# A conditioned S5 block on one core: ten one-column constants on GpSimd, two subtractions on DVE, new instruction orders

## The chip, the cores and the metric

The kernel runs on one core of a Trainium2 chip. The metric is the device time of one execution in microseconds. The core has five instruction queues that run side by side and meet only at semaphores: TensorE (PE), VectorE (DVE), ScalarE (ACT), GpSimd (POOL) and SyncE (SP, which here only issues DMAs).

## What is computed

Sixteen sequences of 256 steps with 256 features go through one block, everything in float32. A conditioning vector `t` per sequence gives scales, shifts and gates. Cut to what matters:

```python
mod = t @ Wm + bm                       # shift_a, scale_a, gate_a, shift_ff, scale_ff, gate_ff
y_mod = ln(y) * (1 + scale_a) + shift_a
# _s5: complex diagonal state space, 64 states
Lam_bar = exp(Lam * dt);  B_bar = ((Lam_bar - 1) / Lam)[:, None] * Bc
xs = associative_scan(x[t] = Lam_bar * x[t-1] + Bu[t])
a_y = 2 * real(xs @ Cc.T) + D_diag * u
y = y + gate_a * a_y
y_norm = ln(y) * (1 + scale_c) + shift_c          # scale_c, shift_c from t @ Wc + bc
y_mod = y_norm * (1 + scale_ff) + shift_ff
return y + gate_ff * (gelu(y_mod @ W1 + b1) @ W2 + b2)
```

## The kernel before

**Tiling.** Two sequences make a group (`GT` = 512 columns), eight groups make the run (`NG` = 8). Inside a group the features, the 128 real and imaginary state parts, or the 1024 hidden features (eight chunks of 128, `NF` = 8) lie on the partitions. A product in float32 quality is made of three passes of TensorE in a rounded format: every operand is split into a high part (a copy with rounding, `...h`) and a low part (the operand minus its high part, `...l`), and `split_product` sums low x high, high x low and high x high (L1056 to L1058). The weights B (`bt`), C (`ct`), W1 and W2 are split once, in the prologue; u, the state, v and h are split for every group.

**One group's way.** DVE takes the statistics of x (`stats_of_x`), GpSimd makes the reciprocal root (`rstd_of_x`) and normalises (`normalise_x`; the first two sequences are normalised on DVE), TensorE turns it (`turn_x`), ScalarE makes the high part of u and DVE the low one (`high_u`, `low_u`), TensorE sums the drive (`sum_drive`). ScalarE swaps real and imaginary halves (`swap_drive`), DVE rotates (`rotate_cos`, `rotate_sin`, `make_drive`), scans (`scan`) and rotates back (`back_cos`, `back_sin`, `make_state`), and splits the state (`high_state`, `low_state`). TensorE sums the states (`sum_states`), DVE adds the skip and the old y (`add_skip`, `make_y1`), TensorE turns y1 (`turn_y1`), then its statistics, its normalisation (`normalise_first_y1` on DVE for the first two sequences, `normalise_y1` on ScalarE for the others), `turn_yn`, `make_v`, `high_v`, `low_v`. Then eight times `f1` (W1), `gelu` twice on ScalarE (once into `h`, once rounded into `hh`), `low_h` on DVE, `f2` (W2), and `make_out`.

**Order.** Every engine's order is written out by hand: a list of calls for the prologue, then a loop over k that runs the stages of four groups interleaved. DVE, ScalarE and GpSimd execute their lists strictly in order, so whatever waits holds everything behind it. Each helper begins with the waits on the semaphores of what it needs.

**The prologue.** Two tables and one column of numbers have to be made before the first scan: dt = exp(log_step) and the magnitude exp(re * dt) with `pow` on GpSimd, the angles and their cosine and sine for 256 steps, and with them the scale k = (Lam_bar - 1) / Lam, which is folded into C. These are one-column instructions on `sc` (128 partitions x 1): `lr2`, `norm`, `inv` (1 / |Lam|^2), `il_r`, `il_i` (Lam times it), `il_rs`, `il_is` (with sign), `lb_r`, `lb_i` (Lam_bar - 1), `k_a`, `k_b`, `k_r`, `k_i`, and twice of them, L781 and `k_r2`. ScalarE's `c_tmp` needs L781's, DVE's `ct` (L788) needs `k_r2`. The step named `mag_made` is L743, `rest_b` is L710. GpSimd makes `btl` (L412), `ctl` (L421), the four `low_w1` (L377) and the four `low_w2` (L382); `w2` lies in the buffer of `h`, so the first `gelu` waits for all four `low_w2`. `keep_busy(k)` on TensorE is four products of zeros whose result nobody reads; they fill its waits.

The waits that matter later, in the helpers: `low_w2(c)` waits for ScalarE's `high_w2(c)`; `turn_y1` and `turn_x` follow `make_y1`; `stats_of_y1` follows `turn_y1`; `f1(g, 0)` waits for both `low_v` of its group; `sum_states` waits for `low_state`.

## Time and profile before

| | |
|---|---|
| Median of 3 runs | 262.05 us (261.84 to 262.38) |
| Profiled execution, its own time | 262.02 us |
| Its span | 260.2 us, 3904 instructions |
| TensorE busy | 250.7 us, 96% |
| DVE busy | 197.5 us, 76% |
| ScalarE busy | 178.7 us, 69% |
| GpSimd busy | 95.6 us, 37% |
| Mean granted TensorE clock | 0.974 of full speed |

Times in the profile run from the start of the span; the profiled execution's own time is 1.8 us longer than its span. A matmul's record is longer than its place in the queue, as the next one overlaps it: what counts is the distance between two starts. The same holds, by less, for short DVE instructions. The granted clock is the share of full speed that TensorE's clock had.

### The profile page before, as it was taken

What the parts mean: (1) busy time and instruction counts of PE and PEld (TensorE: products, weight loads), DVE (VectorE), ACT (ScalarE), POOL (GpSimd) and SP (SyncE); (2) the same over time, 40 slices, a digit from 0 to 9 for tenths busy, and PEclk for the clock granted to TensorE, in tenths of its full rate; (3) what the DMA queues carried; (4) which work ended last, traced back from release to release, by engine and by line L of the source; (5) the groups of instructions that cost most, each with busy time, mean ns of one, the idle gap of its engine ahead of it and who ended that gap; (6) DMA issues with size and microseconds to landing.
All of it is one profiled execution on the core that took longest, in us unless ns stands there. A gap on an engine that the chain in (4) does not pass through costs nothing.

```text
span 260.2 us, 3904 instructions
## 1 busy us (share of the span) xinstructions
PE 250.7 (96%) x1272; PEld 211.0 (81%) x1272; DVE 197.5 (76%) x472; ACT 178.7 (69%) x336; POOL 95.6 (37%) x138
## 2 busy tenths in 40 slices
PE   6898989999999999999999999999999999999994
PEld 5898866888888888888888888888888888887883
DVE  4999899899985989778986898598958784335222
ACT  2289287698758984888488857887589844866430
POOL 2368461977913190309230652147060006000000
PEclk9869599999999999999999999999999999999999
DMA  6999800060020002000100002000200020002002
GB/s 209 418 401 397 337 3 0 4 242 0 3 81 0 0 3 82 1 0 3 48 32 3 0 0 82 4 0 0 83 0 0 0 83 0 1 1 83 0 0 81
DMA packets 9332, 17.45 MB, mean 67 GB/s; under 512 B 864, under 2 KB 5088, under 8 KB 9184
## 3 DMA queue, kind: packets, MB, share of 16 engines
q1 hardware_dynamic: 8880, 16.78, 17.5%
q10 hardware_dynamic: 432, 0.43, 0.5%
q8 instruction: 10, 0.16, 0.3%
q14 instruction: 10, 0.08, 0.1%
HBM read 13.01 MB, written 4.19 MB: 66 GB/s over the span
## 4 chain that ended last, share of the span: by engine, by line
PE 86%; DVE 10%; DMA 1%; issue 1%; ACT 1%; POOL 0%; DVEq 0%; POOLq 0%
PE ps_h L1056 12%; PE ps_h L1058 11%; PE ps_ff L1056 11%; PE ps_h L1057 11%; PE ps_ff L1058 11%; PE ps_ff L1057 11%; PE ps_p L1056 3%; PE ps_p L1099 3%; PE ps_p L1058 3%; PE ps_p L1057 3%; PE ps_q L1148 2%; PE ps_q L1138 2%; DMA pk<-in_pk 1%; DVE stats_a L462 1%; DVE z L530 1%
## 5 line engine op out<-in xcount | busy, mean ns | idle before, releaser
L879 ACT ACTIVATE h<-ps_h,pk 128x512 f32<-128x512 f32 x64 | 44.4, 694 | 53.6 <-PE ps_h L1058 44.2
L609 DVE TENSOR_TENSOR hl<-h,hh 128x512 fp32r<-128x512 f32 x64 | 43.7, 689 | 28.1 <-ACT hh L880 27.3
L1056 PE MATMUL ps_h<-vh,w1l 128*128 128x512 f32 x128 | 51.9, 405 | 0.7 <-DVE vl L603 0.6
L1056 PE MATMUL ps_ff<-hh,w2l 128*128 128x512 f32 x128 | 51.2, 400 | 0.0
L1058 PE MATMUL ps_h<-vh,w1h 128*128 128x512 f32 x128 | 50.4, 394 | 0.0
L1058 PE MATMUL ps_ff<-hh,w2h 128*128 128x512 f32 x128 | 50.3, 393 | 0.0
L1057 PE MATMUL ps_h<-vl,w1h 128*128 128x512 f32 x128 | 50.2, 392 | 0.0
L1057 PE MATMUL ps_ff<-hl,w2h 128*128 128x512 f32 x128 | 49.9, 390 | 0.0
L880 ACT ACTIVATE hh<-ps_h,pk 128x512 fp32r<-128x512 f32 x64 | 44.1, 689 | 0.0
L1056 PEld LDWEIGHTS ps_h<-vh,w1l 128*128 128x128 f32 x128 | 24.1, 188 | 6.2 <-DVE vl L603 1.1
L1058 PEld LDWEIGHTS ps_ff<-hh,w2h 128*128 128x128 f32 x128 | 24.1, 188 | 5.6
L1058 PEld LDWEIGHTS ps_h<-vh,w1h 128*128 128x128 f32 x128 | 24.1, 188 | 5.6
L1057 PEld LDWEIGHTS ps_ff<-hl,w2h 128*128 128x128 f32 x128 | 24.1, 188 | 5.0
L1056 PEld LDWEIGHTS ps_ff<-hh,w2l 128*128 128x128 f32 x128 | 24.1, 188 | 4.6
L1057 PEld LDWEIGHTS ps_h<-vl,w1h 128*128 128x128 f32 x128 | 24.1, 188 | 4.3
L346 POOL TENSOR_SCALAR xn<-xs,neg_a,rstd_a 128x256 f32<-128x256 f32 x28 | 24.9, 896 | 0.8
L357 POOL TENSOR_TENSOR var_b<-mv_b,ln_eps 128x4 f32<-128x4 f32 x7 | 2.1, 299 | 62.1 <-DVE mv_b L584 62.1
L372 POOL TENSOR_SCALAR y<-y,gate_b 128x256 f32<-128x256 f32 x32 | 23.4, 744 | 0.0
L892 ACT ACTIVATE uh<-ps_p,mod 128x256 fp32r<-128x256 f32 x32 | 13.4, 475 | 11.1 <-PE ps_p L1099 6.5
L334 POOL TENSOR_TENSOR var_a<-mv_a,ln_eps 128x4 f32<-128x4 f32 x7 | 3.5, 499 | 46.3 <-DVE mv_a L467 46.3
L1159 PE MATMUL ps_h<-hh 128*128 128x512 f32 x52 | 17.5, 482 | 2.0 <-DVE hh L674 2.0
L904 ACT ACTIVATE skip<-ps_p,skip_shift,skip_scale 128x256 f32<-128x256 f32 x32 | 16.6, 586 | 0.1
(153 smaller groups left out, 467.0 us busy)
## 6 DMA issues: line engine op xcount, KB each, us to landing
y<-in_xt SPq DMA_DIRECT2D x8, 512.0 KB, 12.2
xs<-in_xr SPq DMA_DIRECT2D x7, 512.0 KB, 12.7
...
```

What stands on the lines that cost most here:

```text
L346: pool.tensor_scalar(xn[:, t, :], x_rows(s, j), neg_a[:, t:t + 1], rstd_a[:, t:t + 1], ALU.add, ALU.mult).then_inc(xn_made, 1)
L372: last = pool.tensor_scalar(y_cols(s, d), y_cols(s, d), of(gate_b2, d, s), 1.0, ALU.add, ALU.mult)
L609: dve.tensor_tensor(hl[:, f % HS, :], h[:, f % HS, :], hh[:, f % HS, :].bitcast(F32), ALU.subtract)\
L879: act.activation(h[:, f % HS, :], ps_h[:, f % 2, :], ACT.Gelu_apprx_tanh, bias=vec(V_B1 + f))
L880: act.activation(hh[:, f % HS, :], ps_h[:, f % 2, :], ACT.Gelu_apprx_tanh, bias=vec(V_B1 + f))\
L892: last = act.activation(uh[:, d, slot(s)], bank(ps_p, s, d), ACT.Copy, scale=of(mod, SCALE_A + d, s))
L904: last = act.activation(skip[:, d, slot(s)], bank(ps_p, s, d), ACT.Identity, scale=of(skip_scale, d, s), bias=of(skip_shift, d, s))
L1056: pe.matmul(dst, wl, ah, start=start, stop=False)
L1057: pe.matmul(dst, wh, al, start=False, stop=False)
L1058: return pe.matmul(dst, wh, ah, start=False, stop=stop)
L1099: last = pe.transpose(bank(ps_p, s, d)[:, j * P:(j + 1) * P], xn[:, tile_of(i, j), d * P:(d + 1) * P], ident[:, :])
L1159: pe.matmul(ps_h[:, 1, :], hh[:, 0, 0:P], hh[:, 0, :], start=True, stop=True)
```

## The change

Ten constants go from DVE to GpSimd, each with a semaphore of its own: `il_r`, `il_i`, `il_rs`, `il_is`, `k_b`, `k_i`, `k_a`, L781's, `k_r`, `k_r2`. DVE keeps `lr2`, `norm`, the reciprocal, `lb_r` and `lb_i`. `btl` and `ctl` go from GpSimd to DVE. GpSimd makes `low_w1(1)` directly behind `low_w1(0)`, `low_w1(2)` and `low_w2(0)` behind `make_modulation`, `low_w2(3)` behind `low_w2(2)`, and `low_w1(3)` after `normalise_x(2, 1)`; `add_last_bias` is called one loop later. ScalarE rounds the weights in other places. All five loops' orders are new; TensorE's loop now ends with `sum_drive(k, 1)` and begins with `f1(k - 3, 6)`, which is the same work cut at another point, and `keep_busy(11)` and `(12)` are gone. The helpers themselves stay as they are. The diff, cut to its core (GpSimd, the prologues of DVE, ScalarE and TensorE, the loops of DVE and TensorE):

```diff
@@ @block.gpsimd
             rstd_of_x(0)
-            pool.wait_ge(b_high, 1)
-            pool.tensor_tensor(btl[:, :, :], bt[:, :, :], bth[:, :, :].bitcast(F32), ALU.subtract).then_inc(b_low, 1)
-            rstd_of_x(1)
             pool.wait_ge(re_dt_made, 1)
             pool.tensor_tensor(sc[:, 4:5], e_base[:, :], sc[:, 3:4], ALU.pow).then_inc(mag_raised, 1)
+            rstd_of_x(1)
+            pool.wait_ge(inverse_made, 1)
+            pool.tensor_tensor(sc[:, 18:19], vec(V_LR), sc[:, 17:18], ALU.mult).then_inc(inv_r_made, 1)
+            pool.wait_ge(inverse_made, 1)
+            pool.tensor_tensor(sc[:, 19:20], vec(V_LI), sc[:, 17:18], ALU.mult).then_inc(inv_i_made, 1)
             low_w1(0)
+            low_w1(1)
...
+            pool.wait_ge(lb_r_made, 1)
+            pool.wait_ge(inv_i_made, 1)
+            pool.tensor_tensor(sc[:, 25:26], sc[:, 22:23], sc[:, 19:20], ALU.mult).then_inc(k_b_made, 1)
             rstd_of_x(2)
+            pool.wait_ge(lb_i_made, 1)
+            pool.wait_ge(k_b_made, 1)
+            pool.wait_ge(inv_r_signed, 1)
+            pool.tensor_scalar(sc[:, 27:28], sc[:, 23:24], sc[:, 20:21], sc[:, 25:26], ALU.mult, ALU.subtract)\
+                .then_inc(k_i_made, 1)
...
+            pool.tensor_scalar(sc[:, 29:30], sc[:, 27:28], -2.0, None, ALU.mult).then_inc(k_i2_made, 1)
...
             normalise_x(1, 0)
+            pool.wait_ge(k_r_made, 1)
+            pool.tensor_scalar(sc[:, 28:29], sc[:, 26:27], sign[:, :], 2.0, ALU.mult, ALU.mult).then_inc(k_r2_made, 1)
             normalise_x(1, 1)
-            pool.wait_ge(c_high, 1)
-            pool.tensor_tensor(ctl[:, :], ct[:, :], cth[:, :].bitcast(F32), ALU.subtract).then_inc(c_low, 1)
-            low_w1(1)
+            make_modulation()
+            low_w1(2)
             low_w2(0)
-            make_modulation()
+            rstd_of_y1(0)
             low_w2(1)
-            rstd_of_y1(0)
+            rstd_of_y1(1)
             low_w2(2)
-            rstd_of_y1(1)
             low_w2(3)
             rstd_of_x(3)
             normalise_x(2, 0)
             normalise_x(2, 1)
-            low_w1(2)
             low_w1(3)
-            add_last_bias(0, 0)
             rstd_of_y1(2)
-            add_last_bias(0, 1)
-            for k in range(3, NG + 2):
-                add_last_bias(k - 2, 0)
+            for k in range(3, NG + 3):
                 rstd_of_x(k + 1)
+                add_last_bias(k - 3, 0)
+                add_last_bias(k - 3, 1)
                 normalise_x(k, 0)
-                add_last_bias(k - 2, 1)
                 normalise_x(k, 1)
                 rstd_of_y1(k)
@@ @block.vector
+            after('norm')
+            dve.reciprocal(c(17), c(16)).then_inc(inverse_made, 1)
+            after('mag_rest')
+            dve.wait_ge(mag_raised, 1)
+            dve.tensor_tensor(c(12), c(4), c(13), ALU.mult).then_inc(mag_made, 1)
             after('tu')
             step('tw2', dve.tensor_scalar(turn_w[:, :], turns[:, :], ROUND_TO_1, -ROUND_TO_1, ALU.add, ALU.add))
-            make_gate()
-            normalise_first_x(1)
-            make_shift()
             after('tw2')
             dve.tensor_tensor(turn_f[:, :], turns[:, :], turn_w[:, :], ALU.subtract).then_inc(turns_made, 1)
+            dve.wait_ge(b_high, 1)
+            dve.tensor_tensor(btl[:, :, :], bt[:, :, :], bth[:, :, :].bitcast(F32), ALU.subtract).then_inc(b_low, 1)
...
+            low_u(0, 0)
+            low_u(0, 1)
             after('gate')
             step('gate_d', dve.tensor_tensor(gate_d[:, :, :], mod[:, GATE_A:SHIFT_F, :], pk[:,
                 V_DD:V_DD + ND].unsqueeze(2).to_broadcast([P, ND, NB]), ALU.mult))
-            low_u(0, 0)
             stats_of_x(1, 0)
...
+            stats_of_x(1, 1)
...
+            dve.wait_ge(cos_made, 1)
+            dve.wait_ge(mag_made, 1)
+            dve.tensor_scalar(c(22), cos_t[:, 1:2], c(12), -1.0, ALU.mult, ALU.add).then_inc(lb_r_made, 1)
+            rotate_sin(0)
+            rotate_cos(0, 0)
+            rotate_cos(0, 1)
...
             scan(1)
             back_sin(0)
-            after('k_r2')
+            dve.wait_ge(k_r2_made, 1)
             dve.wait_ge(c_tmp_made, 1)
...
             low_state(0)
             make_state(1)
+            dve.wait_ge(c_high, 1)
+            dve.tensor_tensor(ctl[:, :], ct[:, :], cth[:, :].bitcast(F32), ALU.subtract).then_inc(c_low, 1)
             high_state(1)
+            low_state(1)
             add_skip(0, 0)
-            low_state(1)
...
             make_drive(2)
+            scan(2)
             low_v(0, 0)
-            scan(2)
             low_v(0, 1)
...
             for k in range(3, NG + 3):
+                low_u(k - 1, 0)
+                stats_of_y1(k - 2, 0)
+                low_h(k - 3, 1)
+                stats_of_x(k, 0)
+                low_u(k - 1, 1)
+                low_h(k - 3, 2)
                 rotate_cos(k - 1, 0)
-                add_skip(k - 1, 1)
+                stats_of_y1(k - 2, 1)
                 low_h(k - 3, 3)
...
@@ @block.scalar
-            act.preload_act_table(ACT.Sin)
             act.wait_ge(bt_loaded, 16)
             act.activation(bth[:, :, :], bt[:, :, :], ACT.Copy).then_inc(b_high, 1)
+            act.preload_act_table(ACT.Sin)
+            high_w1(0)
...
+            act.preload_act_table(ACT.Gelu_apprx_tanh)
             swap_scanned(0)
...
             swap_scanned(1)
+            high_w1(2)
...
             high_w2(0)
-            high_w2(1)
-            act.preload_act_table(ACT.Gelu_apprx_tanh)
             high_u(1, 0)
-            high_w2(2)
             high_u(1, 1)
             make_skip(1, 0)
-            high_w2(3)
+            high_w2(1)
             make_skip(1, 1)
+            high_w2(2)
             swap_drive(1, 0)
             swap_drive(1, 1)
             make_v(0, 0)
+            high_w2(3)
+            make_v(0, 1)
             high_v(0, 0)
-            make_v(0, 1)
             high_v(0, 1)
-            high_w1(2)
             swap_scanned(2)
...
@@ @block.tensor
             turn_x(1, 0)
+            keep_busy(7)
             turn_y1(0, 0)
             turn_x(1, 1)
+            keep_busy(8)
             turn_y1(0, 1)
-            keep_busy(7)
             sum_drive(1, 0)
-            keep_busy(8)
             sum_drive(1, 1)
             turn_yn(0, 0)
+            turn_yn(0, 1)
             keep_busy(9)
-            turn_yn(0, 1)
             keep_busy(10)
-            keep_busy(11)
-            keep_busy(12)
             f1(0, 0)
...
+            for k in range(3, NG + 3):
+                f1(k - 3, 6)
+                f2(k - 3, 2)
+                f1(k - 3, 7)
+                f2(k - 3, 3)
...
                 sum_states(k - 1, 0)
                 sum_states(k - 1, 1)
                 f1(k - 2, 0)
                 f1(k - 2, 1)
                 turn_x(k, 0)
                 turn_y1(k - 1, 0)
-                turn_y1(k - 1, 1)
                 f1(k - 2, 2)
                 turn_x(k, 1)
+                f2(k - 2, 0)
                 f1(k - 2, 3)
-                f2(k - 2, 0)
-                f2(k - 2, 1)
                 f1(k - 2, 4)
                 sum_drive(k, 0)
+                turn_y1(k - 1, 1)
+                f2(k - 2, 1)
+                f1(k - 2, 5)
                 sum_drive(k, 1)
```

## Rows read from the trace of the kernel before

**Rows 1.** The page's busy time and share of the span, by engine

```profile
PE 250.7 (96%) x1272; PEld 211.0 (81%) x1272; DVE 197.5 (76%) x472; ACT 178.7 (69%) x336; POOL 95.6 (37%) x138
```

**Rows 2.** TensorE's waits: us in total, times, longest

```profile
PE ps_p L1056 <- DVE state_l L561: 1.2, 1, 1.2
...
PE ps_h L1056 <- DVE vl L603: 0.6, 1, 0.6
```

**Rows 3.** TensorE's timeline: start us, us, instruction, output<-inputs

```profile
42.83 0.50 PE L1056 MATMUL ps_h<-vh,w1l 128*128 128x512 f32 x1 [0.63 <-DVE vl L603]
...
98.47 0.28 PE L1056 MATMUL ps_p<-state_h,ctl 128*128 128x256 f32 x1
...
126.09 0.28 PE L1056 MATMUL ps_p<-state_h,ctl 128*128 128x256 f32 x1
...
256.13 0.40 PE L1058 MATMUL ps_ff<-hh,w2h 128*128 128x512 f32 x1
```

**Rows 4.** DVE's timeline, the long ones of the prologue and `ct`

```profile
7.00 0.69 DVE L710 SCALAR_TENSOR_TENSOR sc<-sc 128x1 f32<-128x1 f32 x1
...
13.77 0.54 DVE L743 TENSOR_TENSOR sc<-sc 128x1 f32<-128x1 f32 x1
...
21.47 0.61 DVE L788 SCALAR_TENSOR_TENSOR ct<-cab,sc,c_tmp 128x256 f32<-128x256 f32 x1
...
22.68 0.83 DVE L556 CAST state_h<-state 128x256 fp32r<-128x256 f32 x1
23.43 1.49 DVE L541 TENSOR_TENSOR back_s<-z_sw,sin_t 128x256 f32<-128x256 f32 x1
24.84 1.51 DVE L561 TENSOR_TENSOR state_l<-state,state_h 128x256 fp32r<-128x256 f32 x1
```

**Rows 5.** DVE's timeline, a constant and a 128x256 tensor-tensor

```profile
17.64 0.15 DVE L768 TENSOR_TENSOR sc<-sc 128x1 f32<-128x1 f32 x1
...
19.99 0.42 DVE L522 TENSOR_TENSOR drive<-rot_c,rot_s 128x256 f32<-128x256 f32 x1
```

**Rows 6.** GpSimd's timeline from 17.8 to 26.1 us

```profile
17.85 3.96 POOL L346 TENSOR_SCALAR xn<-xs,neg_a,rstd_a 128x256 f32<-128x256 f32 x4
...
23.32 1.32 POOL L377 TENSOR_TENSOR w1l<-w,w1h 128x512 fp32r<-128x512 f32 x1
24.60 1.47 POOL L382 TENSOR_TENSOR w2l<-h,w2h 128x512 fp32r<-128x512 f32 x1
```

**Rows 7.** DVE's timeline, the last stretch before `f1(0, 0)`

```profile
35.28 0.33 DVE L588 TENSOR_TENSOR var_b<-mv_b,ln_eps 128x2 f32<-128x2 f32 x1
35.53 0.47 DVE L507 SCALAR_TENSOR_TENSOR rot_c<-ps_p,bd,cos_t 128x256 f32<-128x256 f32 x1
...
39.76 0.69 DVE L522 TENSOR_TENSOR drive<-rot_c,rot_s 128x512 f32<-128x512 f32 x1
...
40.97 1.22 DVE L530 TENSOR_TENSOR_SCAN z<-decay,drive 128x512 f32<-128x512 f32 x1
```

**Rows 8.** ScalarE's timeline from 33.7 to 38.9 us

```profile
33.76 0.64 ACT L965 ACTIVATE w2h<-h 128x512 fp32r<-128x512 f32 x1
...
37.99 1.02 ACT L946 ACTIVATE v<-ps_q,shift_v,scale_v 128x256 f32<-128x256 f32 x2
```

**Rows 9.** Stretches: length, busy us by engine (instructions), granted clock, DMA share, GB/s

```profile
24.00:28.00 4.00, 2.77 (x17) 2.52 (x16) 3.97 (x7) 1.76 (x2) 2.08 (x2) 0.62 1.05 400
28.00:32.00 4.00, 4.00 (x20) 3.93 (x20) 3.09 (x8) 1.36 (x3) 3.16 (x7) 0.53 0.89 344
32.00:36.00 4.00, 3.52 (x22) 2.82 (x21) 3.86 (x15) 3.21 (x7) 2.31 (x3) 1.00 0.02 8
```

**Rows 10.** TensorE's timeline, `keep_busy(3)` and `(7)`

```profile
14.64 1.91 PE L1159 MATMUL ps_h<-hh 128*128 128x512 f32 x4
...
32.29 1.17 PE L1159 MATMUL ps_h<-hh 128*128 128x512 f32 x4
```

**Rows 11.** DVE's timeline, `low_u(1, 0)` and the wait before it

```profile
31.48 0.88 DVE L486 SCALAR_TENSOR_TENSOR ul<-ps_p,mod,uh 128x256 fp32r<-128x256 f32 x2 [0.78 <-ACT uh L892]
```

More of the change, by code:

```diff
@@ L677, in _ @@
             step('rest', dve.tensor_scalar(c(1), vec(V_LS), E_REST, 1.0, ALU.mult, ALU.add))
-            step('lr2', dve.tensor_tensor(c(15), lr, lr, ALU.mult))
-            after('lr2')
-            step('norm', dve.scalar_tensor_tensor(out=c(16), in0=li, scalar=li, in1=c(15), op0=ALU.mult, op1=ALU.add))
-            after('norm')
-            step('inv', dve.reciprocal(c(17), c(16)))
             dve.wait_ge(dt_raised, 1)
@@ L699, in _ @@
             after('turn')
+            step('rest_a', dve.scalar_tensor_tensor(out=c(8), in0=c(7), scalar=-TWO_PI_A, in1=c(5), op0=ALU.mult,
+                op1=ALU.add))
+            dve.wait_ge(re_dt_made, 1)
+            step('mag_rest', dve.tensor_scalar(c(13), c(3), E_REST, 1.0, ALU.mult, ALU.add))
+            stats_of_x(0, 0)
+            after('turn')
             dve.wait_ge(pool_consts, 1)
             step('tf', dve.tensor_scalar(turn_f[:, :], steps[:, :], c(7), None, ALU.mult))
-            after('turn')
-            step('rest_a', dve.scalar_tensor_tensor(out=c(8), in0=c(7), scalar=-TWO_PI_A, in1=c(5), op0=ALU.mult,
-                op1=ALU.add))
-            after('dt')
-            dve.tensor_tensor(c(3), lr, c(2), ALU.mult).then_inc(re_dt_made, 1)
-            after('tf')
-            step('tw', dve.tensor_scalar(turn_w[:, :], turn_f[:, :], ROUND_TO_1, -ROUND_TO_1, ALU.add, ALU.add))
             after('rest_a')
@@ L747, in _ @@
                 .then_inc(skip_made, 1)
-            low_u(0, 1)
-            stats_of_x(1, 1)
-            after('il_i')
-            step('il_is', dve.tensor_tensor(c(21), c(19), sign[:, :], ALU.mult))
+            dve.wait_ge(cos_made, 1)
[4 more added lines that the diff above has]
+            rotate_cos(0, 1)
             dve.wait_ge(sin_made, 1)
             dve.wait_ge(mag_made, 1)
-            step('lb_i', dve.tensor_tensor(c(23), sin_t[:, 1:2], c(12), ALU.mult))
-            rotate_cos(0, 0)
-            after('lb_i', 'il_is')
-            step('k_a', dve.tensor_tensor(c(24), c(23), c(21), ALU.mult))
-            dve.wait_ge(cos_made, 1)
-            dve.wait_ge(mag_made, 1)
-            step('lb_r', dve.tensor_scalar(c(22), cos_t[:, 1:2], c(12), -1.0, ALU.mult, ALU.add))
-            rotate_sin(0)
+            dve.tensor_tensor(c(23), sin_t[:, 1:2], c(12), ALU.mult).then_inc(lb_i_made, 1)
+            make_drive(0)
+            rotate_sin(1)
+            scan(0)
+            make_drive(1)
+            back_cos(0)
             after('gate_d')
@@ L765, in _ @@
                 .then_inc(skip_made, 1)
-            make_drive(0)
-            after('lb_r')
-            step('k_b', dve.tensor_tensor(c(25), c(22), c(19), ALU.mult))
-            after('k_a')
-            step('k_r', dve.scalar_tensor_tensor(out=c(26), in0=c(22), scalar=c(18), in1=c(24), op0=ALU.mult,
-                op1=ALU.add))
-            scan(0)
-            after('k_b', 'il_rs')
-            step('k_i', dve.scalar_tensor_tensor(out=c(27), in0=c(23), scalar=c(20), in1=c(25), op0=ALU.mult,
-                op1=ALU.subtract))
-            rotate_cos(0, 1)
-            rotate_sin(1)
-            back_cos(0)
-            make_drive(1)
-            after('k_i')
-            dve.tensor_scalar(c(29), c(27), -2.0, None, ALU.mult).then_inc(k_i2_made, 1)
-            after('k_r')
-            step('k_r2', dve.tensor_scalar(c(28), c(26), sign[:, :], 2.0, ALU.mult, ALU.mult))
             scan(1)
             back_sin(0)
-            after('k_r2')
+            dve.wait_ge(k_r2_made, 1)
             dve.wait_ge(c_tmp_made, 1)
@@ L857, in _ @@
                 make_y1(k - 1, 0)
+                add_skip(k - 1, 1)
                 make_y1(k - 1, 1)
                 low_h(k - 2, 0)
[L860 to L866 removed]
         @block.scalar
@@ L1039, in _ @@
                 gelu(k - 2, 0)
+                high_u(k, 0)
                 gelu(k - 2, 1)
-                high_u(k, 0)
                 gelu(k - 2, 2)
```

171 lines of the change are left out of this document (82 added, 89 removed).

## The prediction

> **What bounds the kernel now.** I read the page's busy line first: TensorE is busy for 250.7 of 260.2 us [rows 1]. TensorE's waits then show that it hardly waits at all: 1.2 us for the low part of the first state and 0.6 us for `vl`, both before its first product with W1 [rows 2]. Its timeline says the rest: `f1(0, 0)` starts at 42.83 us, the last product starts at 256.13, and from one first `sum_states` of a group to the next (98.47 to 126.09 and so on) it is 27.6 us with no gap [rows 3]. So the time is: start of `f1(0, 0)`, plus 213.3 us of TensorE work that the change leaves as it is, plus some 4 us for the last outputs. The eight dummy products that go (`keep_busy(11)`, `(12)`) only filled a wait. The question is when `low_v(0, 1)` ends on DVE. DVE runs almost without a gap from 3.95 to 42.78 us, so I add up its work, its blocked time and its idle time there.
>
> The reader should see one more thing in DVE's timeline: instructions that take far longer than their kind. `state_h` took 0.83 us, `back_s` 1.49 and `state_l` 1.51, where a 128x256 tensor-tensor takes 0.42 [rows 4, 5]. The second ends 0.28 us after GpSimd's `w1l` (23.32 to 24.64) ends, the third 0.28 us after `w2l` (24.60 to 26.07) [rows 6]. A GpSimd subtraction with two SBUF inputs holds up a DVE instruction with two SBUF inputs until it is over; the two then take turns. DVE work with an input in PSUM, and bn_stats, ran through such subtractions at its usual length. Blocked in this way before: 0.54 + 1.07 + 1.09 us there, 0.54 at `rest_b`, 0.39 at `mag_made`, 0.17 at `var_b` [rows 4, 7], 3.8 us in all.
>
> **The constants.** Ten one-column instructions leave DVE: `k_b` is 0.15 us long and takes 0.07 of the queue, as the next starts behind it at 17.71; those with two operations take up to 0.13. I count 0.85 us for the ten. Two subtractions come: `btl` and `ctl`, 128x256, 0.33 us each by the place of `drive` in the queue (0.42 long, the next starts 0.33 later) [rows 5]. Work: -0.2 us. I keep -0.5 to +0.1 as bounds.
>
> **The start.** Four of the constants used to fill DVE's wait for the first power on GpSimd. Now the chain `dt`, `angle`, `turn_up`, `turn`, `rest_a` runs with nothing between, and a dependent one-column step starts only when the one before is over, 0.18 us instead of 0.07. `stats_of_x(0, 0)` starts at about 5.5 instead of 4.87: +0.6 us (0.3 to 0.9).
>
> **Blocks after the change.** The subtractions have new places; I place each by its own releaser.
> `low_w1(0)` and `low_w1(1)` now follow each other at about 12 to 14.8 us, and meet either `btl` (if GpSimd is first) or `gate_d` (if DVE is): about 1.0 us either way.
> At 22.7 to 26.3 there is none: -2.7 us, the gain of the change.
> `low_w2(1)` waits for ScalarE's `high_w2(1)`, which now follows `high_u(1, 1)` and `make_skip(1, 0)`: 0.9 + 0.63 us after `uh` is ready, GpSimd starts [rows 8]. DVE needs 0.8 + 1.06 us from the same moment to the tiny `var_b` of `stats_of_y1(0, 1)`. It falls into the subtraction, about 0.9 us (0 to 1.2), where it cost 0.17 before [rows 7].
> `low_w2(3)` waits for `high_w2(3)`, now behind `make_v(0, 0)`. From the start T of `rotate_cos(1, 0)` (35.53 before), ScalarE swaps twice and starts `make_v(0, 0)` at T+2.46 [rows 8]; with 0.9 and 0.6 us for that and the high part, GpSimd starts at T+4.05 and stays for 1.28. DVE's `make_drive(2)` is due at T+4.23 [rows 7] and waits till T+5.35: 1.0 us (0 to 1.3), nothing there before.
> Sum: 1.0 + 0.9 + 1.0 = 2.9 against 3.8 before: -0.9 us.
>
> **The wait for `ct`.** `ct` now needs `k_r2` from GpSimd. `lb_r` comes out at 17.2; behind it GpSimd has `k_b`, `rstd_of_x(2)` (1.6 us), four constants and both halves of `normalise_x(1, 0)`, and each waits its turn behind DVE's two-input work: `xn` took 0.99 us apiece in such a stretch (four in 3.96) [rows 6]. That puts `k_r2` at about 22.4. DVE would be ready at about 21.5, as before [rows 4]: +0.9 us (0.2 to 1.5). All of DVE's scan and state work queues behind this wait.
>
> **The middle.** `low_state(1)` ends near 26, two microseconds sooner, yet the lead shrinks in TensorE's queue. The granted clock was 0.62 and 0.53 from 24 to 32 us and 1.00 after it [rows 9]: most of this stretch ran at 1.2 GHz, after a TensorE with only sixteen-column products and a wait. `keep_busy(7)` now stands between `turn_x(1, 0)` and `turn_y1(0, 0)`. Four such products took 1.91 us at the low level and 1.17 us at the high one [rows 10]. So `turn_y1(0, 0)` ends near 32, and DVE, which waited 0.8 us for `uh` already before [rows 11], waits 0.8 for it again, 0.9 for the turned y1, and 0.3 for the first sum of states: +1.0 us against before (-0.2 to 1.5).
>
> `scan(2)` now directly follows `make_drive(2)`, which it needs: +0.1 us. `low_v(0, 0)` and `(0, 1)` both stand before `f1` in either order.
>
> **After 42.8 us** I walked one group through the new orders with the durations of before. ScalarE gets `gelu(k, 7)` 0.3 us after `f2(k, 3)`, then the swap, `back_sin`, state and its low part, and arrives within 0.3 us of `sum_states`, as before; GpSimd's one-input work in that stretch ends some 2 us earlier now. `turn_y1(k, 1)` later costs nothing, as its statistics come 8 us before `gelu(k, 6)`. Nothing is charged (0 to 0.3 us a group if that cover is gone). The tail is unchanged.
>
> **Sum.** -0.2 + 0.6 - 0.9 + 0.9 + 1.0 + 0.1 = +1.5 us. The profiled execution took 262.02 us, as good as the median of 262.05. 262.02 + 1.5 = 263.5 us.
>
> **A rule weighed.** GpSimd's four `xn` (17.85 to 21.81, one input each) did not lengthen DVE's two-input work beside them (`drive` at 19.99 took 0.42); only GpSimd's own became longer [rows 5, 6]. The Trainium skill says otherwise (SBUF — State Buffer, Who interferes with whom): whichever of the two starts first holds the shared port pair for the whole instruction, and it makes no exception for a one-input GpSimd operation. For the subtractions the trace agrees with it (above). By the rule `normalise_x(1, 1)`, now beside DVE's `ct` and state work, would hold that up too.
>
> **Rivals.**
> A, the forecast, 263.5, chance 0.42 (262.9 to 264.5).
> B, the clock. TensorE now has dense state sums from about 25.6 us on, an idle stretch shorter than the one before 26.50. If the clock is back at 2.4 GHz by the time of `keep_busy(7)`, at about 29 us, its four products take 0.7 us less (1.17 against 1.91 long [rows 10]) and the waits of the middle shrink with them: -1.4, so 262.1 us. Against it: from 28 to 32 us the clock of before stayed low under TensorE work without a gap [rows 9]. 0.20.
> C, ends faster: the subtractions miss DVE's two-input work. The margins are 0.2 us at `make_drive(2)` and 0.3 at `var_b`; `low_w2(1)` that is over before `var_b`, or `low_w2(3)` that comes before the last `rotate_sin`'s end and fits beside `rotate_cos(1, 1)`, gives back 0.9 + 1.0, and a `k_r2` in time 0.7: 263.5 - 2.6 = 260.9 us. It decides from one block missed and `k_r2` in time on. 0.28.
> D, worse: one-input GpSimd work blocks as well (the two `xn` of `normalise_x(1, 1)`, 1.2 us), or the low clock outlasts 32 us, or the loop stalls by 0.2 us in each of seven groups: each about +1.3, so 264.8 us. 0.10. By the skill's rule above the sum would be this case's.
>
> **Chances.** A measurement here tells 0.2% (0.52 us) from no change: bounds 261.53 and 262.57. Slower: nearly all of A (0.40), a fifth of B (0.04), D (0.10) = 0.54. Same: 0.02 of A, 0.13 of B, 0.03 of C = 0.18. Faster: 0.25 of C and 0.03 of B = 0.28. The range reaches from C's price to A's upper bound: 260.7 to 264.7; A's own is 262.9 to 264.5.
>
> **What would show it.** Right: `f1(0, 0)` at 44.0 to 44.8 us and no gap after it; DVE idle ahead of `ct` on GpSimd's `k_r2`; a `make_drive(2)` of some 1.7 us beside `w2l`; a `var_b` of about 1 us; `turn_y1(0, 0)` behind four slow dummy products; no long `back_s`. Wrong: `make_drive(2)` at 0.7 us (C); a granted clock of 1.00 from 28 us on (B); a group longer than 27.7 us or new waits of TensorE after `f1(0, 0)` (D). The forecast fails most easily by the blocks, whose price depends on tenths of a microsecond.

## The result, and the profile after

| | before | after |
|---|---|---|
| Median | 262.22 us (261.84 to 262.92, 4 runs) | 265.86 us (265.35 to 267.84, 4 runs) |
| Profiled execution, its own time | 262.02 us | 265.35 us |
| Its span | 260.2 us | 263.5 us |
| `f1(0, 0)` starts at | 42.83 us [rows 3] | 44.66 us |
| From there to the end of the span | 217.4 us | 218.8 us |

The changed kernel is slower: ratio 1.015, 95% interval 1.0093 to 1.0206. The sign was the forecast one, but 265.86 us lies outside the range of 260.7 to 264.7. The table splits the loss of the profiled execution: 1.8 us ahead of `f1(0, 0)`, 1.4 us behind it, where I had put nothing. Of all executions below one is left out of its kernel's ratio as a slow one: 267.00 us, of the changed kernel with the dummies back and `high_w2(3)` early, whose other nine have a median of 262.87.

The page's busy line, and TensorE's waits (us in total, times, longest):

```profile
PE 250.1 (95%) x1264; PEld 210.0 (80%) x1264; DVE 199.4 (76%) x464; ACT 180.3 (68%) x337; POOL 105.5 (40%) x146
```

```profile
PE ps_h L1066 <- DVE vl L636: 2.7, 1, 2.7
...
PE ps_p L1066 <- DVE ctl L810: 1.9, 1, 1.9
```

TensorE has eight products fewer and is busy for about as long. Its wait before `f1(0, 0)` was 0.6 us and is 2.7; the one before the first state sum was 1.2 and is 1.9 [rows 2].

TensorE's timeline:

```profile
26.78 0.58 PE L1066 MATMUL ps_p<-state_h,ctl 128*128 128x256 f32 x1 [1.93 <-DVE ctl L810]
...
30.30 1.45 PE L1169 MATMUL ps_h<-hh 128*128 128x512 f32 x4
31.59 0.60 PE L1148 MATMUL ps_q<-ident,y 128*128 128x128 f32 x4
...
39.90 2.08 PE L1169 MATMUL ps_h<-hh 128*128 128x512 f32 x8
44.66 0.80 PE L1066 MATMUL ps_h<-vh,w1l 128*128 128x512 f32 x1 [2.68 <-DVE vl L636]
45.25 0.63 PE L1067 MATMUL ps_h<-vl,w1h 128*128 128x512 f32 x1
...
47.81 0.47 PE L1067 MATMUL ps_h<-vl,w1h 128*128 128x512 f32 x1
48.12 0.39 PE L1068 MATMUL ps_h<-vh,w1h 128*128 128x512 f32 x1
```

The eight dummies (`keep_busy(9)`, `(10)`) end at 41.98 us, then TensorE stands still for 2.68 us. From 44.66 to 47.81 seven products take 3.15 us, 0.43 from start to start past the first; from 48.12 on it is 0.23. Seven at 0.23 are 1.6 us, so 1.5 us are lost there. The stretches (columns as in [rows 9]; the granted clock is the third number from the right) say why:

```profile
24.00:28.00 4.00, 2.07 (x10) 1.96 (x10) 3.97 (x12) 2.76 (x6) 1.24 (x2) 0.51 1.05 400
28.00:32.00 4.00, 4.00 (x20) 3.60 (x20) 3.02 (x8) 0.84 (x2) 3.52 (x8) 0.64 0.91 349
...
40.00:44.00 4.00, 1.98 (x10) 1.30 (x8) 3.93 (x6) 2.79 (x6) 1.30 (x1) 1.00 0.00 0
44.00:48.00 4.00, 3.34 (x8) 2.67 (x9) 3.83 (x11) 1.08 (x3) 0.38 (x2) 0.57 0.00 0
```

The clock is low for most of the time from 24 to 32 us, as before [rows 9], and again from 44 to 48 us, just when the first real W1 products run.

DVE's timeline:

```profile
7.59 0.75 DVE L495 BATCH_NORM_STATS2 stats_a<-xs 128x6 f32<-128x256 f32 x2 [0.61 <-DMA xs<-in_xr]
...
12.42 1.50 DVE L765 TENSOR_TENSOR btl<-bt,bth 128x256 fp32r<-128x256 f32 x1
...
23.55 0.76 DVE L801 SCALAR_TENSOR_TENSOR ct<-cab,sc,c_tmp 128x256 f32<-128x256 f32 x1 [1.56 <-POOL sc L456]
24.23 0.41 DVE L581 TENSOR_TENSOR state<-back_c,back_s 128x256 f32<-128x256 f32 x1
24.57 0.41 DVE L568 TENSOR_TENSOR back_c<-z,cos_t 128x256 f32<-128x256 f32 x1
...
25.31 0.41 DVE L574 TENSOR_TENSOR back_s<-z_sw,sin_t 128x256 f32<-128x256 f32 x1
25.64 0.41 DVE L594 TENSOR_TENSOR state_l<-state,state_h 128x256 fp32r<-128x256 f32 x1
...
26.96 0.43 DVE L594 TENSOR_TENSOR state_l<-state,state_h 128x256 fp32r<-128x256 f32 x1
...
31.56 0.88 DVE L519 SCALAR_TENSOR_TENSOR ul<-ps_p,mod,uh 128x256 fp32r<-128x256 f32 x2 [0.64 <-ACT uh L900]
...
35.39 0.92 DVE L621 TENSOR_TENSOR var_b<-mv_b,ln_eps 128x2 f32<-128x2 f32 x1
...
40.46 1.70 DVE L555 TENSOR_TENSOR drive<-rot_c,rot_s 128x512 f32<-128x512 f32 x1
```

`back_s` and `state_l`, 1.49 and 1.51 us long before [rows 4], take 0.41; `var_b` went from 0.33 to 0.92 and the last `drive` from 0.69 to 1.70 [rows 7]; `ct` starts 2.08 us later [rows 4]. At 6.98 us DVE stood still for 0.61 us until the DMA of `xs` had landed, a wait that DVE didn't have before.

GpSimd's timeline:

```profile
12.04 0.18 POOL L429 TENSOR_TENSOR sc<-pk,sc 128x1 f32<-128x1 f32 x1
12.18 2.88 POOL L389 TENSOR_TENSOR w1l<-w,w1h 128x512 fp32r<-128x512 f32 x2
...
19.57 1.16 POOL L443 TENSOR_SCALAR sc<-sc 128x1 f32<-128x1 f32 x1
20.70 0.32 POOL L447 TENSOR_TENSOR sc<-sc 128x1 f32<-128x1 f32 x1
21.00 0.69 POOL L449 TENSOR_SCALAR sc<-sc 128x1 f32<-128x1 f32 x1
21.67 0.54 POOL L452 TENSOR_SCALAR sc<-sc 128x1 f32<-128x1 f32 x1
22.19 1.09 POOL L358 TENSOR_SCALAR xn<-xs,neg_a,rstd_a 128x256 f32<-128x256 f32 x2
23.26 0.26 POOL L456 TENSOR_SCALAR sc<-sc,sign 128x1 f32<-128x1 f32 x1
23.49 1.75 POOL L358 TENSOR_SCALAR xn<-xs,neg_a,rstd_a 128x256 f32<-128x256 f32 x2
...
40.31 1.30 POOL L394 TENSOR_TENSOR w2l<-h,w2h 128x512 fp32r<-128x512 f32 x1 [1.96 <-ACT w2h L973]
```

A one-column constant takes 0.18 us at 12.04 and the last one, with two operations, 0.26 at 23.26, when DVE stood waiting for it. But the four from 19.57 on took 2.6 us together, while DVE scanned and rotated.

### The profile page after: what moved, and what is told of

The parts are those of the page before. It is cut to its first block, busy times and chain, and to the rows that moved or that the text cites. A ratio compares the mean times of both kernels' runs of the same rounds, so it can differ in the third digit from the quotient of the medians.

```text
span 263.5 us, 3893 instructions
## 1 busy us (share of the span) xinstructions
PE 250.1 (95%) x1264; PEld 210.0 (80%) x1264; DVE 199.4 (76%) x464; ACT 180.3 (68%) x337; POOL 105.5 (40%) x146
## 4 chain that ended last, share of the span: by engine, by line
PE 83%; DVE 7%; POOL 3%; issue 3%; DMA 2%; SPq 0%; ACT 0%; DVEq 0%; POOLq 0%
PE ps_h L1066 12%; PE ps_h L1068 11%; PE ps_h L1067 11%; PE ps_ff L1066 11%; PE ps_ff L1068 11%; PE ps_ff L1067 11%; PE ps_p L1066 3%; PE ps_p L1068 3%; PE ps_p L1067 3%; PE ps_p L1109 2%; PE ps_q L1158 2%; PE ps_q L1148 2%; DMA xs<-in_xr 2%; POOL w1l L389 1%; DVE drive L555 1%
## 5 line engine op out<-in xcount | busy, mean ns | idle before, releaser
L1066 PE MATMUL ps_ff<-hh,w2l 128*128 128x512 f32 x128 | 52.1, 407 | 0.0
L1067 PE MATMUL ps_h<-vl,w1h 128*128 128x512 f32 x128 | 50.9, 398 | 0.0
L369 POOL TENSOR_TENSOR var_b<-mv_b,ln_eps 128x4 f32<-128x4 f32 x7 | 3.8, 549 | 97.1 <-DVE mv_b L617 97.1
L384 POOL TENSOR_SCALAR y<-y,gate_b 128x256 f32<-128x256 f32 x32 | 27.5, 874 | 0.0
L358 POOL TENSOR_SCALAR xn<-xs,neg_a,rstd_a 128x256 f32<-128x256 f32 x28 | 27.2, 981 | 0.1
L1169 PE MATMUL ps_h<-hh 128*128 128x512 f32 x44 | 15.3, 497 | 2.0 <-DVE hh L707 2.0
L603 DVE SCALAR_TENSOR_TENSOR y<-ps_p,mod,y 128x256 f32<-128x256 f32 x32 | 14.0, 478 | 3.7 <-PE ps_p L1068 3.5
```

Source lines behind the costliest of these rows:

```text
L358: pool.tensor_scalar(xn[:, t, :], x_rows(s, j), neg_a[:, t:t + 1], rstd_a[:, t:t + 1], ALU.add, ALU.mult).then_inc(xn_made, 1)
L384: last = pool.tensor_scalar(y_cols(s, d), y_cols(s, d), of(gate_b2, d, s), 1.0, ALU.add, ALU.mult)
L603: last = dve.scalar_tensor_tensor(out=y_cols(s, d), in0=bank(ps_p, s, d), scalar=of(mod, GATE_A + d, s), in1=y_cols(s, d), op0=ALU.mult, o ...
L1066: pe.matmul(dst, wl, ah, start=start, stop=False)
L1067: pe.matmul(dst, wh, al, start=False, stop=False)
L1169: pe.matmul(ps_h[:, 1, :], hh[:, 0, 0:P], hh[:, 0, :], start=True, stop=True)
```

## The experiments

My theory after the result was that the changed kernel loses at five places, (a) the pause before `f1(0, 0)`, which brings the clock down under real work, (b) `low_w2(3)` beside `make_drive(2)`, (c) the dummies in front of `turn_y1`, (d) the wait of `ct`, (e) `ctl` on DVE. The main rival for (a): the dummies only filled a wait, and the slow products come from something else in the new orders. The kernels of one group ran on one chip beside the kernel before, whose median was 262.06 us in the first, 262.05 in the second and 261.97 in the third. The last three columns are of each kernel's profiled execution, the wait being TensorE's ahead of `f1(0, 0)`. A profiled execution can lie up to 1.5 us from its kernel's median (262.67 against 263.92 us, 261.92 against 260.46), and the difference of two kernels' ratios is uncertain by about 1 us either way. Group 2 ran on another chip than groups 1 and 3.

| group | kernel | median, us | ratio, 95% | `f1(0, 0)` | wait | from there to the end |
|---|---|---|---|---|---|---|
| 1 | changed, again | 266.21 | 1.0151 (1.0132 to 1.0170) | 44.92 | 2.67 | 218.9 |
| 1 | changed, dummies back | 264.09 | 1.0091 (1.0059 to 1.0124) | 44.11 | 0.85 | 217.6 |
| 1 | changed, `high_w2(3)` early | 264.07 | 1.0072 (1.0051 to 1.0093) | 44.34 | 0 | 218.3 |
| 1 | before, without the dummies | 263.72 | 1.0060 (1.0045 to 1.0075) | 42.71 | 2.46 | 219.4 |
| 2 | dummies back, `k_r2` ahead | 263.92 | 1.0067 (1.0039 to 1.0095) | 43.23 | 0.85 | 217.7 |
| 2 | dummies back, `high_w2(3)` early | 263.10 | 1.0040 (1.0021 to 1.0059) | 42.96 | 0 | 217.5 |
| 2 | before, two low parts later | 260.46 | 0.9932 (0.9901 to 0.9963) | 42.69 | 0.62 | 217.4 |
| 2 | changed, all repairs | 262.24 | 0.9996 (0.9974 to 1.0018) | 41.64 | 0 | 217.6 |
| 3 | dummies back, (7) and (8) too | 263.00 | 1.0050 (1.0033 to 1.0068) | 43.56 | 0.85 | 217.6 |
| 3 | dummies back, `ctl` on GpSimd | 264.86 | 1.0109 (1.0082 to 1.0136) | 44.88 | 0.86 | 217.6 |
| 3 | before, all low parts later | 260.41 | 0.9937 (0.9924 to 0.9950) | 40.44 | 1.34 | 217.5 |
| 3 | dummies back, constants on DVE | 264.22 | 1.0076 (1.0053 to 1.0099) | 44.74 | 0.86 | 217.6 |

The last column is the firmest: 217.4 to 217.7 us in nine kernels with either loop order, and more in the four executions (the changed kernel's first one is the fourth) whose clock was low under the first real products, from the start or from 1.5 us after it.

### The changed kernel again

> The changed kernel as it is, on the chip of the next three runs, as their measure. Its profile showed f1(0, 0) at 44.66 us instead of 42.83, TensorE idle for 2.7 us before it, and a low granted clock from 44.4 to 47.8 us that the kernel before doesn't have. Expected again: about 3.6 us over the kernel before, f1(0, 0) near 44.7, and one low stretch or two right after it.

It repeats the loss: 4.15 us by the medians. The granted clock was 0.63 from 44 to 48 us. Its way to `f1(0, 0)` was another than in the first profile: `ct` started 0.78 us earlier (22.77 us), but then DVE waited 1.15 us for the first state sums (0.31 in the first profile), and `y<-y,skip` took 1.58 us beside GpSimd's `w1l` and `w2l` (0.68 in the first profile).

### The dummies back in the changed kernel

```diff
             keep_busy(10)
+            keep_busy(11)
+            keep_busy(12)
             f1(0, 0)
```

> The changed kernel with the eight dummy products keep_busy(11) and (12) put back before f1(0, 0). Clock theory: the wait of 2.7 us after the last dummy product let the clock fall just as the real work starts; in the profile seven or eight 512-column products took 0.43 instead of 0.23 us, 1.6 us in all. With the filler the wait is 0.8 us, the clock stays, f1(0, 0) still starts near 44.7, and the time falls by 1.6 us or more (to about 2 us over the kernel before). Rival, that the order of the first group after f1(0, 0) costs the time: no change from the changed kernel, within 0.3 us.

TensorE's timeline:

```profile
39.34 3.92 PE L1169 MATMUL ps_h<-hh 128*128 128x512 f32 x16
44.11 0.51 PE L1066 MATMUL ps_h<-vh,w1l 128*128 128x512 f32 x1 [0.85 <-DVE vl L636]
44.45 0.40 PE L1067 MATMUL ps_h<-vl,w1h 128*128 128x512 f32 x1
```

2.1 us of the 4.15 come back. 1.3 us of it lies behind `f1(0, 0)` (218.9 against 217.6 us): its products are at 0.23 us from the first one on. The other 0.8 us is an earlier `f1(0, 0)` (44.11 against 44.92), and the dummies can't make its input `vl` earlier: the execution with them did not have the 1.58 us `y` and waited 0.31 us for the state sums, both well ahead of the dummies. So the dummies are worth 1.3 us in this pair of profiles.

### The dummies gone from the kernel before

```diff
             keep_busy(10)
-            keep_busy(11)
-            keep_busy(12)
             f1(0, 0)
```

> The kernel before without keep_busy(11) and (12), nothing else. Clock theory: TensorE then idles for about 2.5 us before f1(0, 0) instead of 0.6, the granted clock falls near 43 us, and the time rises by 1.6 us with f1(0, 0) unmoved at 42.8. Rival, that the filler only fills: no change (within 0.3 us).

TensorE's timeline and the stretch from 44 to 48 us:

```profile
39.08 1.17 PE L1159 MATMUL ps_h<-hh 128*128 128x512 f32 x4
42.71 0.50 PE L1056 MATMUL ps_h<-vh,w1l 128*128 128x512 f32 x1 [2.46 <-DVE vl L603]
43.05 0.39 PE L1057 MATMUL ps_h<-vl,w1h 128*128 128x512 f32 x1
...
44.61 0.63 PE L1057 MATMUL ps_h<-vl,w1h 128*128 128x512 f32 x1
```

```profile
44.00:48.00 4.00, 4.00 (x12) 3.15 (x11) 3.79 (x8) 2.29 (x4) 3.52 (x4) 0.57 0.00 0
```

This is the run that decides (a). `f1(0, 0)` doesn't move (42.71 against 42.83 us), no order is new, and the time rises by 1.66 us. The first products still run at the high level; from 44.20 us on they follow each other at 0.43 instead of 0.23 us, up to 47.6. The Trainium skill (TensorE: Matmul & The Clock Gate, HAM oscillation — how this bites in real kernels) tells of a kernel in which TensorE waits for a DMA in every round, is throttled for it and starts the next round at the low level. The trace agrees in that the low level follows the pause; it differs in that here the first six products behind the pause still ran at the high one. One thing stays open: only the profiled execution shows where the clock was low. Two of the other three had a mean granted clock of 0.980, as high as the highest of the kernel before beside them (0.972 to 0.980), and took 263.63 and 263.67 us all the same.

### The high part of W2's last quarter made early

```diff
             high_w2(2)
+            high_w2(3)
             swap_drive(1, 0)
             swap_drive(1, 1)
             make_v(0, 0)
-            high_w2(3)
             make_v(0, 1)
```

Without the dummies back:

> The changed kernel with high_w2(3) before swap_drive(1, 0), so that GpSimd's low_w2(3) starts near 38.4 instead of 40.3 us. Block theory: make_drive(2) takes 0.7 instead of 1.7 us, rotate_sin(2) is held up by 0.3 us instead, f1(0, 0) starts 0.5 to 0.9 us earlier, the wait of TensorE shrinks to some 1.9 us; the time falls by 0.7 us, and by 1.6 more if the shorter wait keeps the clock up. Rival, that the block is hidden by ScalarE's make_v and high_v: make_drive(2) gets short but f1(0, 0) stays at 44.6.

With them:

> The changed kernel with the earlier high_w2(3) and with keep_busy(11) and (12) back. If the earlier subtraction gained 2.1 us by itself and the filler 2.0 by itself, and both gained through the clock, together they don't add: low_w2(3) is worth only its block, 0.7 to 0.9 us, on top of the filler: 263.3 us. Rival, that the two are independent: 262.0 us, the time of the kernel before.

DVE's and TensorE's timelines of the second:

```profile
39.77 0.69 DVE L555 TENSOR_TENSOR drive<-rot_c,rot_s 128x512 f32<-128x512 f32 x1
```

```profile
39.12 3.90 PE L1169 MATMUL ps_h<-hh 128*128 128x512 f32 x16
42.96 0.50 PE L1066 MATMUL ps_h<-vh,w1l 128*128 128x512 f32 x1
```

`drive` is back at 0.69 us and the time falls by 1.0 us against the dummies alone (263.10 against 264.09): the block at `make_drive(2)` cost what its length says, as far as these intervals can tell. Without the dummies the move gave 2.1 us by the medians (264.07 against 266.21), so that the two repairs, 2.1 us each alone, give 3.1 together and not 4.2. In the profile without the dummies back the clock was already down before 40 us (0.89 from 36 to 40, 0.50 from 40 to 44), so that eight dummies took 3.76 us, no pause was left ahead of `f1(0, 0)`, and the first real products still ran at the low level.

### The last constant ahead of `normalise_x(1, 0)`

```diff
-            normalise_x(1, 0)
             pool.wait_ge(k_r_made, 1)
             pool.tensor_scalar(sc[:, 28:29], sc[:, 26:27], sign[:, :], 2.0, ALU.mult, ALU.mult).then_inc(k_r2_made, 1)
+            normalise_x(1, 0)
             normalise_x(1, 1)
```

> The changed kernel with keep_busy(11) and (12) back, and with k_r2 on GpSimd ahead of normalise_x(1, 0) instead of behind it. Measure: the filled kernel, 264.1 us, ct at 23.4. Theory of the ct wait: ct starts 0.9 to 1.1 us earlier and the wait before it falls from 2.1 to about 1.1 us; as the states and y1 follow directly, about 0.8 us of it arrives at f1(0, 0): 263.3 us. Rival, that TensorE's low clock and dummy products in the middle take the lead away, as the forecast said of the earlier lead: f1(0, 0) moves by less than 0.3 us, 264.0 us.

By the profiles the theory held: DVE's wait fell from 2.13 to 1.17 us, `ct` started at 22.43 instead of 23.42 us and `f1(0, 0)` at 43.23 instead of 44.11. What is left of the wait is the lateness of the constants before. By the medians it did not: 263.92 against 264.09 us is no difference that these intervals can tell. The profiled execution was the fastest of eight (262.67 to 265.11 us), and why the gain doesn't reach the median stays open.

### The ten constants back on DVE

```diff
+            step('k_i', dve.scalar_tensor_tensor(out=c(27), in0=c(23), scalar=c(20), in1=c(25), op0=ALU.mult,
+                op1=ALU.subtract))
...
-            dve.wait_ge(k_r2_made, 1)
+            after('k_r2')
             dve.wait_ge(c_tmp_made, 1)
```

> The changed kernel with the filler back (264.09 us) and the ten constants back on DVE, between the same large operations as before the change or near them. Theory: that they went to GpSimd didn't shorten the path: DVE has 0.85 us more work, but the wait of ct for the last constant (2.1 us with the filler, 1.6 us without) goes, of which the low clock behind it takes some back: 263.0 to 263.5 us. Rival: the wait only stood where DVE would have waited for TensorE and ScalarE anyway, so that only the added work shows: 264.9 us.

DVE's timeline:

```profile
13.66 0.42 DVE L741 TENSOR_TENSOR btl<-bt,bth 128x256 fp32r<-128x256 f32 x1
...
23.05 0.41 DVE L547 TENSOR_TENSOR back_s<-z_sw,sin_t 128x256 f32<-128x256 f32 x1
23.39 0.61 DVE L795 SCALAR_TENSOR_TENSOR ct<-cab,sc,c_tmp 128x256 f32<-128x256 f32 x1
```

No wait is left, and yet `ct` starts at 23.39 us, where the run with only the dummies back starts it at 23.42 behind a wait of 2.13: the wait's place is filled, by the added work and by a list that was already late (`btl` starts at 13.66 us here and at 11.84 there). Of these 1.8 us, 0.98 were a wait of DVE for the DMA of `xs`, which the other execution doesn't have, so the two profiles don't compare cleanly. By the medians it is 264.22 against 264.09 us: neither expectation held. Moving the ten constants neither gains nor loses more than the 1 us that can be told.

### `ctl` back on GpSimd

```diff
             normalise_x(1, 1)
+            pool.wait_ge(c_high, 1)
+            pool.tensor_tensor(ctl[:, :], ct[:, :], cth[:, :].bitcast(F32), ALU.subtract).then_inc(c_low, 1)
             make_modulation()
...
             make_state(1)
-            dve.wait_ge(c_high, 1)
-            dve.tensor_tensor(ctl[:, :], ct[:, :], cth[:, :].bitcast(F32), ALU.subtract).then_inc(c_low, 1)
             high_state(1)
```

> The changed kernel with the filler back (264.09 us) and one of the two subtractions back on GpSimd: ctl is made there behind normalise_x(1, 1), as before the change. Theory: DVE gets back 0.33 us of work (its 0.41 us instruction), but nothing that TensorE waits for comes earlier, since GpSimd's ctl takes 0.7 us and stands in turns with DVE's two-input operations; 263.8 to 264.3 us. Rival: the wait of sum_states for ctl (1.9 us) is the path, and the move to DVE made it, so that taking it back gives about the whole of that wait: 262.5 us.

264.86 us: above what either side expected, and not better, so (e) falls. TensorE then waits for `state_l` instead of `ctl`, 1.7 us, and `back_s` took 0.93 us beside GpSimd's `ctl`. `f1(0, 0)` starts 0.77 us later than with only the dummies back (44.88 against 44.11), and 0.60 us of that is again a wait for the DMA of `xs`. What TensorE waits for here is the lateness of DVE's whole list.

### `keep_busy(7)` and `(8)` behind `turn_y1(0, 1)`

```diff
-            keep_busy(7)
             turn_y1(0, 0)
             turn_x(1, 1)
-            keep_busy(8)
             turn_y1(0, 1)
+            keep_busy(7)
             sum_drive(1, 0)
+            keep_busy(8)
             sum_drive(1, 1)
```

> The changed kernel with the filler keep_busy(11), (12) back (264.09 us, ratio 1.0091) and with keep_busy(7) and (8) moved back to where the kernel before has them, behind turn_y1(0, 1). Theory (the middle of the prediction): the four slow dummies, 1.45 to 2.05 us at the low clock, stood in front of turn_y1(0, 0) and made everything behind it late; without them f1(0, 0) starts 0.5 to 1.0 us earlier, 263.1 to 263.6 us. Rival: the dummies only filled a wait for make_y1 and for the residual of the first group, and f1 doesn't move: 264.1 us. Second rival: they are what brings the clock back at 32 us; without them it comes back later, the middle gets longer by some 1 us: 265 us.

263.00 against 264.09 us is 1.1 us by the medians, and `f1(0, 0)` starts 0.55 us earlier in the profiles (43.56 against 44.11). The theory's price held; the clock was back at 32 us all the same (granted clock 1.00 from 32 to 36 us). Its mechanism isn't shown. In the profile with only the dummies back `keep_busy(7)` took 1.17 us, which is its length at the high level, and from `state_h` of the second sequence to the second `var_b` DVE needed 8.46 us with (7) and (8) ahead and 8.48 without. DVE's timeline, with only the dummies back and then in this run:

```profile
34.98 0.78 DVE L621 TENSOR_TENSOR var_b<-mv_b,ln_eps 128x2 f32<-128x2 f32 x1
```

```profile
34.88 0.33 DVE L621 TENSOR_TENSOR var_b<-mv_b,ln_eps 128x2 f32<-128x2 f32 x1
```

0.45 of the 0.55 us is a shorter block at this `var_b`: without the dummies ScalarE's `high_w2(1)` came 0.62 us earlier, and GpSimd's `low_w2(1)` with it (33.89 instead of 34.46 us). The rest is there before the state sums.

### All repairs in the changed kernel

Dummies back, `k_r2` ahead, (7) and (8) back, `low_w1(2)` behind `normalise_x(2, 0)`, and all of `high_w2` early:

```diff
             high_w2(0)
+            high_w2(1)
+            high_w2(2)
+            high_w2(3)
             high_u(1, 0)
...
             make_modulation()
-            low_w1(2)
             low_w2(0)
-            rstd_of_y1(0)
             low_w2(1)
+            rstd_of_y1(0)
             rstd_of_y1(1)
```

> The changed kernel with every found cost mended: keep_busy(11) and (12) back, keep_busy(7) and (8) where they were before, k_r2 ahead of normalise_x(1, 0), all four high_w2 in ScalarE's wait before high_u(1, 0), low_w2(0) and (1) directly behind make_modulation, (2) and (3) behind rstd_of_y1(1), low_w1(2) behind normalise_x(2, 0). If the blocks, the ct wait, the dummy products and the clock are the whole difference, the sum is 44.7 - 0.9 (ct) - 0.8 (var_b) - 0.8 (make_drive) - 0.5 (dummy products) = 41.7 us for f1(0, 0), 1.1 us earlier than in the kernel before: 261.0 us. Rival, that something in the new orders after f1(0, 0) costs as well: f1(0, 0) at 41.7 us but a time over 261.8 us.

262.24 us, level with the kernel before, and the rival's answer by the medians. `f1(0, 0)` starts at 41.64 us, as the theory had it, when the sixteen dummies end, and behind it the profile shows 217.6 us, nothing new; this execution took 261.06 us, where the theory said 261.0. But it was the second fastest of ten (260.88 to 263.17 us). Where the others spend the 1.2 us that the median is longer no profile shows. The three repairs with a price by medians, 2.1 + 1.0 + 1.1, add up to the 4.15 us that were lost, but each is uncertain by about 1 us, the first two don't simply add (above), and this kernel has further repairs in it, so that the agreement proves little. Shown is (a); (b) and (c) are supported by medians and profiles, (c) by way of another block than I had thought; (d) shows a cost in one profile and none in the medians.

### The kernel before with GpSimd's low parts later

```diff
-            low_w1(1)
-            low_w2(0)
             make_modulation()
+            low_w1(1)
+            low_w2(0)
             low_w2(1)
             rstd_of_y1(0)
```

> The kernel before with low_w1(1) and low_w2(0) behind make_modulation, that is the one part of the change that was to gain. Block theory: state_h, back_s and state_l of the first two sequences take 0.3, 0.4 and 0.4 us and the states are done 2.7 us earlier; two new blocks at the two tiny var_b (0.7 us each) and TensorE's low clock between 25 and 32 us take part of it back: f1(0, 0) 0.5 to 1.3 us earlier, 261.2 us. Rival, that the lead is lost whole before f1(0, 0), as in the changed kernel: 262.1 us or more.

260.46 us, faster than both kernels. The prediction had called the blocks of that place the gain of the change (2.7 us); moving these two low parts alone is worth 1.6 by the medians. The profiled execution is no witness of it: it took 261.92 us, second slowest of ten (258.99 to 262.36), with `f1(0, 0)` at 42.69 us. Its `ct` started 1.35 us late (22.82 instead of 21.47), behind a wait of 0.87 us for a TensorE product of the conditioning, which ran at a low clock (0.59 from 8 to 12 us, 0.91 in the kernel before). `back_s` and `state_l` took 0.41 us each in it, and the first `var_b` 0.95.

The second version puts `low_w2(0)` behind `rstd_of_y1(0)` and the other three behind `rstd_of_y1(1)`:

> The kernel before with four of GpSimd's steps in another order: low_w1(1) behind make_modulation, low_w2(0) behind rstd_of_y1(0), and low_w2(1) to (3) behind rstd_of_y1(1). The run with low_w1(1) and low_w2(0) moved together behind make_modulation gave 260.46 us; there var_b(0) still stood 0.95 us beside a low part (0.32 us alone). Theory: a low part costs what it holds up of the two-input operations on DVE's path; here it stands beside stats_b, ul and yn, so another 0.6 us goes: 259.9 us. Rival: the low parts now end at 38.8 us and stand beside rot_s, drive or vl, each 0.6 to 1.0 us longer, and the gain is given back: 260.5 to 261.2 us.

TensorE's, DVE's and GpSimd's timelines, and the stretch from 24 to 28 us:

```profile
24.73 0.36 PE L1056 MATMUL ps_p<-state_h,ctl 128*128 128x256 f32 x1
...
40.44 0.50 PE L1056 MATMUL ps_h<-vh,w1l 128*128 128x512 f32 x1 [1.34 <-DVE vl L603]
```

```profile
23.65 0.41 DVE L561 TENSOR_TENSOR state_l<-state,state_h 128x256 fp32r<-128x256 f32 x1
...
36.76 1.30 DVE L522 TENSOR_TENSOR drive<-rot_c,rot_s 128x512 f32<-128x512 f32 x1
```

```profile
33.26 4.25 POOL L382 TENSOR_TENSOR w2l<-h,w2h 128x512 fp32r<-128x512 f32 x3
```

```profile
24.00:28.00 4.00, 3.70 (x28) 3.11 (x27) 3.93 (x11) 2.16 (x4) 1.85 (x6) 1.00 1.04 398
```

`state_l` took 1.51 us before [rows 4] and takes 0.41 here; the first state sum starts at 24.73 instead of 26.50 us with no wait, and the granted clock from 24 to 28 us is 1.00 where it was 0.62 [rows 9]. A part is given back at `drive`, 1.30 us beside the last `w2l`. Its median, 260.41 us, equals that of the first version: nearly the rival's answer (260.5 us or more), and not the theory's (259.9). The profiled execution, 259.65 us, was the fastest of six.

## Why the prediction was right and wrong

**The step that failed:** "The eight dummy products that go (`keep_busy(11)`, `(12)`) only filled a wait", and with it "213.3 us of TensorE work that the change leaves as it is". They also held the clock. I had used the granted clock for the middle, from the same rows, and not asked it of the pause that the change widened: it leaves eight dummies fewer and a later `f1`, from 0.63 to 2.68 us of pause. The price is 1.4 us in the profiled execution, 1.7 us alone in the kernel before, and 2.1 us back in the changed one by the medians, of which 1.3 lie behind `f1(0, 0)` in the profiles. 262.02 + 1.83 + 1.4 = 265.25 us, against 265.35 measured. In the other three executions of the changed kernel the mean granted clock was 0.961 (0.967 in the profiled one), and they took 265.75 to 267.84 us.

**The walk to `f1(0, 0)`** gave +1.5 us and 44.0 to 44.8; it was +1.83, at 44.66. That it came so close is in part luck: two terms were too small or missing, and one too large. By its terms:

- The start, forecast +0.6: `stats_of_x(0, 0)` at 5.41 instead of 4.87 us, +0.54. Behind it came the 0.61 us in which DVE waited for the DMA of `xs`, which no term had. The second profile of the changed kernel doesn't have this wait.
- The new blocks, forecast 1.0 + 0.9 + 1.0: `btl` 1.50 us, 1.08 over the 0.42 of its kind; `var_b` 0.92, 0.76 over its 0.16; `drive` 1.70, 1.01 over its 0.69. 2.85 us. Right, and for the right reason (the early `high_w2(3)` took the last one away).
- The wait for `ct`, forecast 0.9: 1.56 us, so 0.66 too small. My sum to 22.4 leaves some 1.5 us for the four constants; beside DVE's two-input work they took 2.6. `lb_r` also came 0.5 us later than forecast, and the two `xn` took 1.09 us where I had 1.98. That `ct` would be held back by GpSimd was right. Whether it costs on balance is not shown: `f1(0, 0)` came 0.88 us earlier in a profile when half of the wait went, but neither that run (263.92 us) nor the constants on DVE (264.22 us) moved the median.
- The blocks that go, forecast -2.7 us: `back_s` and `state_l` give 1.08 and 1.10 us and `state_h` 0.34 more, but `ct` came 2.08 us later, so that the first state sum started at 26.78 instead of 26.50 us.
- The middle, forecast +1.0, from parts that add up to 1.2 (0.8 + 0.9 + 0.3 - 0.8). DVE waited 0.31 us for the state sums and 0.64 for `uh`, 0.95 in all against 0.78 before, and not at all for the turned y1, which arrived during `low_u`. From `state_h` of the second sequence to the second `var_b` it was 8.75 us against 8.55, so +0.2, but in the second profile of the changed kernel 9.79, so +1.2. `keep_busy(7)` took 1.45 us, between its lengths at the two levels. The 1.1 us of the run with (7) and (8) moved back is no proof of this term: in its profile the gain lay at `var_b`.

**The rule weighed.** DVE's `state` and `back_c` at 24.23 and 24.57 us took 0.41 us beside the two `xn` from 23.49 to 25.24. By the Trainium skill's rule (SBUF — State Buffer, Who interferes with whom) they would have waited; the trace again says that a one-input GpSimd operation doesn't hold DVE up for its length. Single instructions there were 0.15 to 0.2 us longer all the same: `ct` took 0.76 us (0.61 before) and the first `state_h` 0.49 (0.28 for the second, with GpSimd idle).

**The rivals.** B fell: the granted clock was 0.64 from 28 to 32 us. C fell: every block came. D had nearly the price (+1.3 us), but none of its mechanisms: no stall behind `f1`, no blocking by `xn`, a granted clock of 1.00 from 32 to 44 us. The clock falling anew at the first real products was in no rival, so the range ended 1.2 us short of the median. (The range is also 0.2 us wider at each end than the prices that it is said to run between, 260.9 and 264.5.)
